# Near keys' relative values in one unit of 2-query blocks on four column tiles, in place of four units of 4-query blocks

**Profiler page.** One profiled execution on the slowest core, in us unless ns is written; L12 is line 12 of the kernel. 1 busy time (PEld: TensorE's weight loads), 2 busy tenths in 40 slices (PEclk: granted clock), 3 DMA queues, 4 the chain that ended last, 5 costly groups with the idle time before them and its releaser, 6 DMA issues. The chain is left out here.

```text
span 2380.6 us, 49031 instructions
## 1 busy us (share of the span) xinstructions
PE 2282.5 (96%) x19244; PEld 1182.6 (50%) x19244; DVE 1906.6 (80%) x3711; ACT 1429.9 (60%) x2720; POOL 600.4 (25%) x355
## 2 busy tenths in 40 slices
PE   7989999999999999999999999999999997999997
PEld 3515544444444444444444454444444444666665
DVE  6777888888888888888888888888888725999996
ACT  3406666666666666666666666666666673444442
POOL 5502222323322222222222222232332220111111
PEclk9959999999999999999999999999999998999999
DMA  5733533332333343433332333333222221111110
GB/s 157 199 88 91 138 85 93 94 95 83 92 92 92 97 110 96 108 99 96 92 93 84 99 98 85 92 97 92 83 83 84 76 77 43 45 44 44 47 50 20
DMA packets 275667, 210.43 MB, mean 88 GB/s; under 512 B 17058, under 2 KB 266628, under 8 KB 275332
## 3 DMA queue, kind: packets, MB, share of 16 engines
q1 hardware_dynamic: 274308, 203.37, 30.9%
q0 software_dynamic: 1152, 4.19, 0.6%
HBM read 113.35 MB, written 93.34 MB: 87 GB/s over the span
## 5 line engine op out<-in xcount | busy, mean ns | idle before, releaser
L1118 DVE TENSOR_REDUCE amax<-psA 128x1 f32<-128x512 f32 x2048 | 1300.5, 683 | 274.2 <-PE psA L828 270.1
L1085 ACT ACTIVATE probs<-psS 128x512 f32<-128x512 f32 x1792 | 927.3, 610 | 378.9 <-PE psS L936 378.9
L828 PE MATMUL psA<-keys,queries 96*128 96x512 bf16 x2048 | 772.0, 390 | 3.1 <-DVE amax L1118 1.9
L936 PE MATMUL psS<-queries,keys 102*128 102x512 bf16 (+7 forms) x2176 | 604.2, 342 | 0.1
L850 PE MATMUL psC<-probs,vals 128*32 128x512 f32 (+7 forms) x4352 | 475.0, 524 | 0.5 <-ACT probs L1085 0.5
L786 POOL TENSOR_TENSOR band_probs<-band_probs,side 128x2048 f32<-128x2048 f32 x64 | 288.9, 4534 | 515.6 <-PE psC L948 515.6
L828 PEld LDWEIGHTS psA<-keys,queries 96*128 96x128 bf16 x2048 | 195.3, 97 | 319.8 <-DVE amax L1118 179.3
L936 PEld LDWEIGHTS psS<-queries,keys 102*128 102x128 bf16 (+1 forms) x2176 | 205.9, 98 | 184.4 <-ACT rel_scores L1064 29.9
L1080 ACT ACTIVATE band_probs<-psS 128x512 f32<-128x512 f32 x256 | 153.0, 598 | 152.2 <-PE psS L925 152.0
L850 PEld LDWEIGHTS psC<-probs,vals 128*32 128x32 f32 (+1 forms) x4352 | 89.1, 102 | 193.8 <-ACT probs L1085 137.5
L1442 PE MATMUL psG<-w_gate_up_T,f_xqT 128*128 128x352 f32 x512 | 160.4, 467 | 0.9 <-ACT f_xqT L1496 0.9
(11 more groups left out here) (161 smaller groups left out, 2014.3 us busy)
## 6 DMA issues: line engine op xcount, KB each, us to landing
rel_skew<-rel_scores SPq DMA_DIRECT2D x32, 2048.0 KB, 7.5
rel_near<-rel_skew SPq DMA_DIRECT2D x64, 1024.0 KB, 8.2
keys<-k_ring SPq DMA_DIRECT2D x48, 256.0 KB, 5.8
queries<-q_parts SPq DMA_DIRECT2D x192, 64.0 KB, 2.4
ctx_d<-rden SPq DMA_DIRECT2D x32, 256.0 KB, 2.3
ctx_in<-ctx_d SPq DMA_DIRECT2D x32, 256.0 KB, 2.7
q_parts<-parts SPq DMA_DIRECT2D x16, 384.0 KB, 3.0
k_ring<-parts SPq DMA_DIRECT2D x12, 384.0 KB, 3.3
```

The lines of the kernel that those rows point to most:

```text
L828: t.matmul(small("M", m, n), qs[0:NR, qb, h, u * P:(u + 1) * P], keys[0:NR, par, h, c0:c0 + NQ], start=True, stop=True).then_inc(small_rea ...
L936: ins = t.matmul(bank[:, o:o + k], keys[0:nr, par, h, c0:c0 + P], qs[0:nr, qb, h, q0:q0 + k], start=True, stop=True, skip_group_check=True)
L1085: ins = a.activation(probs[:, n % 4, half], src, ACT.Exp)
L1118: v.reduce_max(amax[:, pair, k:k + 1], small("M", m, n), AX.X).then_inc(small_taken, 1)
```

**Old kernel.**

| what | before |
|---|---|
| time, median of 3 runs | 2383.76 us (2382.85 to 2384.37) |
| the profiled execution | 2382.3 us, span in the trace 2380.6 us |
| TensorE matmul busy | 2282.5 us (96%), 19244 instructions |
| TensorE weight load busy | 1182.6 us (50%) |
| VectorE busy | 1906.6 us (80%) |
| ScalarE busy | 1429.9 us (60%) |
| GpSimd busy | 600.4 us (25%) |
| granted TensorE clock, mean | 0.981 of 2.4 GHz |

**Reference program.**

```python
idx = jnp.arange(s)
dist = jnp.clip(idx[None, :] - idx[:, None], -R, R) + R      # R = 64
pe_k = rel_emb_k[dist]
pe_v = rel_emb_v[dist]
...
score = einsum('bhqd,bhkd->bhqk', q, k) + einsum('bhqd,qkd->bhqk', q, pe_k)
attn = softmax(score, axis=-1)
ctx = einsum('bhqk,bhkd->bhqd', attn, v) + einsum('bhqk,qkd->bhqd', attn, pe_v)
```

**Patch.** The near keys' relative values come as one unit of 64 matmuls on 4 column tiles of 32, each for 2 queries, in place of four units of 8 matmuls on 2 column tiles of 64, each for 4 queries. The unit fills one whole bank of the ring, with one mask of 512 elements per partition and one fold. `ORDER` is rewritten around it: P stands once, in step 8, and F once, in step 10; one M each leaves steps 1, 4 and 6, and one each comes to steps 3, 7 and 10; D stands earlier in step 1, and B directly behind the near values (V of step 2).

```diff
-                ch.link(v.tensor_add(c.mask_q[:], c.mask_v[:, 0:4], c.mask_v[:, 4:8]))
+                ch.link(v.tensor_reduce(c.mask_q[:], c.mask_v[:].rearrange("p (j q) -> p q j", q=2), AX.X, ALU.add))
...
 ORDER = (
-    "SMSMVMSMSMMM", "SMSMMSMMSMMD", "SMSMVMMBSSM", "SMSSMSVM",
-    "SMSSMSMVRM", "SMSSMSVRM", "SMSSMSMVRM", "SMSSMSVRM",
-    "SMSSMSMVPM", "SMSSMSMVPM", "SMSSMSMVFPM", "SMSSMSMVPM",
-    "SMSSMSVFM", "SMSSMSVMT", "SMSSMSVM", "SMSSMSVM",
+    "SMSMVMSMSMMM", "SMSMMSDMSMM", "SMSMMVBSMSM", "SMSMSMSVM",
+    "SMSSMSVRM", "SMSSMSVRM", "SMSSMSVRM", "SMSMSMSVRM",
+    "SMSMSMSVPM", "SMSMSMSVM", "SMSMSMSMVFM", "SMSMSMSVM",
+    "SMSSMSVM", "SMSSMSVMT", "SMSSMSVM", "SMSSMSVM",
 )
...
-        relp = sb("rel_products", [P, 2, NQ])
+        relp = sb("rel_products", [P, NQ])
...
-                def positions(k):
-
-                    slot_free("P", it, k)
-                    if k == 0:
-                        pe.wait_ge(band_mixed, it + 1)
-                    src = band[:, 0].rearrange("p h u (b q) -> p (h u) b q", q=4)
-                    for r in range(4):
-                        for side in range(2):
-                            block = 8 * k + 2 * r + side
-                            y = P - 4 - 4 * block
-                            ins = t.matmul(small("P", it, k)[64 * side:64 * side + 64, r * 64:(r + 1) * 64].rearrange("p (x q) -> p x q", q=4),
-                                           c.tv[:, y:y + 4, :].rearrange("p y d -> p (y d)"), src[:, :, block, :],
+                def positions():
+
+                    slot_free("P", it)
+                    pe.wait_ge(band_mixed, it + 1)
+                    src = band[:, 0].rearrange("p h u (b q) -> p (h u) b q", q=2)
+                    for r in range(16):
+                        for part in range(4):
+                            block = 4 * r + part
+                            y = P - 2 - 2 * block
+                            ins = t.matmul(small("P", it)[32 * part:32 * part + 32, r * 32:(r + 1) * 32].rearrange("p (x q) -> p x q", q=2),
+                                           c.tv[:, y:y + 2, :].rearrange("p y d -> p (y d)"), src[:, :, block, :],
                                            start=True, stop=True, skip_group_check=True)
                     ins.then_inc(small_ready, 1)
 
-                def fold_positions(cc):
-
-                    pe.wait_ge(small_taken, taken("P", it, 2 * cc + 1))
-                    for side in range(2):
+                def fold_positions():
+
+                    pe.wait_ge(small_taken, taken("P", it))
+                    for part in range(4):
                         for h in range(HG):
-                            src = relp[:, cc % 2, :].rearrange("p (h u r q) -> p h u r q", h=HG, u=CH, q=4)[:, h]
-                            out = psC[32 * h:32 * h + 32, :].rearrange("p (u c r s q) -> p u c r s q", u=CH, c=2, r=8, s=2)
-                            t.matmul(out[:, :, cc, :, side, :], c.fold[:, side, :], src, start=False, stop=False, skip_group_check=True)
+                            src = relp[:].rearrange("p (h u r q) -> p h u r q", h=HG, u=CH, q=2)[:, h]
+                            out = psC[32 * h:32 * h + 32, :].rearrange("p (u r s q) -> p u r s q", u=CH, r=16, s=4)
+                            t.matmul(out[:, :, :, part, :], c.fold[:, part, :], src, start=False, stop=False, skip_group_check=True)
...
-                def mask_positions(k):
-                    ready("P", it, k)
-                    cc, r0 = k // 2, k % 2 * 4
-
-                    v.tensor_tensor(relp[:, cc, :].rearrange("p (x r q) -> p r x q", r=8, q=4)[:, r0:r0 + 4],
-                                    small("P", it, k)[:, 0:DREL].rearrange("p (r x q) -> p r x q", r=4, q=4),
-                                    c.mask_q[:, None, None, :].broadcast_to([P, 4, APAIRS, 4]), ALU.mult).then_inc(small_taken, 1)
+                def mask_positions():
+                    ready("P", it)
+
+                    v.tensor_tensor(relp[:].rearrange("p (x r q) -> p r x q", r=16, q=2),
+                                    small("P", it).rearrange("p (r x q) -> p r x q", r=16, q=2),
+                                    c.mask_q[:, None, None, :].broadcast_to([P, 16, APAIRS, 2]), ALU.mult).then_inc(small_taken, 1)
```

More of the change, by code:

```diff
@@ L399, in masks @@
                 dve.wait_ge(k_masks, 3)
-                ch.link(v.tensor_add(c.mask_q[:], c.mask_v[:, 0:4], c.mask_v[:, 4:8]))
+                ch.link(v.tensor_reduce(c.mask_q[:], c.mask_v[:].rearrange("p (j q) -> p q j", q=2), AX.X, ALU.add))
                 ch.link(v.tensor_reduce(c.head[:], c.ident[:].rearrange("p (h c) -> p h c", h=HG)[:, :, 0:HD], AX.X, ALU.add))
                 ch.link(v.memset(c.fold[:], 0.0))
-                for half in range(2):
-                    rows = slice(64 * half, 64 * half + 64)
-                    ch.link(v.tensor_reduce(c.fold[rows, half, 0:HD], c.ident[rows].rearrange("p (g d) -> p d g", d=HD), AX.X, ALU.add))
+                for part in range(4):
+                    rows = slice(32 * part, 32 * part + 32)
+                    ch.link(v.tensor_reduce(c.fold[rows, part, 0:HD], c.ident[rows].rearrange("p (g d) -> p d g", d=HD), AX.X, ALU.add))
             moments(0)
@@ L510, in __init__ @@
         self.mask_v = sb("mask_v", [P, 8])
-        self.mask_q = sb("mask_q", [P, 4])
+        self.mask_q = sb("mask_q", [P, 2])
         self.head = sb("head_rows", [P, HG])
-        self.fold = sb("fold", [P, 2, 32])
+        self.fold = sb("fold", [P, 4, 32])
         self.tv = sb("tv", [P, P, HD])
@@ L545 @@
 SEQ = UNITS + RUNITS
-PSTEP = 8
 ORDER = (
-    "SMSMVMSMSMMM", "SMSMMSMMSMMD", "SMSMVMMBSSM", "SMSSMSVM",
-    "SMSSMSMVRM", "SMSSMSVRM", "SMSSMSMVRM", "SMSSMSVRM",
-    "SMSSMSMVPM", "SMSSMSMVPM", "SMSSMSMVFPM", "SMSSMSMVPM",
-    "SMSSMSVFM", "SMSSMSVMT", "SMSSMSVM", "SMSSMSVM",
+    "SMSMVMSMSMMM", "SMSMMSDMSMM", "SMSMMVBSMSM", "SMSMSMSVM",
+    "SMSSMSVRM", "SMSSMSVRM", "SMSSMSVRM", "SMSMSMSVRM",
+    "SMSMSMSVPM", "SMSMSMSVM", "SMSMSMSMVFM", "SMSMSMSVM",
+    "SMSSMSVM", "SMSSMSVMT", "SMSSMSVM", "SMSSMSVM",
 )
@@ L624, in small_slots @@
                 elif kind == "P":
-                    add("P", it, step - PSTEP)
+                    add("P", it)
                 elif kind in "DB" and it:
@@ L991, in iteration @@
                         elif kind == "P":
-                            positions(step - PSTEP)
+                            positions()
                         elif kind == "F":
-                            fold_positions((step - PSTEP) // 2 - 1)
+                            fold_positions()
                         elif kind == "D":
@@ L1181, in iteration @@
                         elif kind == "P":
-                            mask_positions(step - PSTEP)
+                            mask_positions()
                         elif kind == "D" and not first:
```

**Forecast.** VectorE was taken to set the pace where the change acts. Per iteration, 1.0 us of its work plus about 0.5 us of waits, less 0.5 us for the block, times 32 gave 32 us: forecast 2352 us, range 2326 to 2382.

**After the run.** The edit hardly moved the run time (-0.45%).

The changed kernel takes 2372.22 us (median of five runs, 2370.87 to 2376.86), against 2383.76 us before: a ratio of 0.9955 with a 95% interval of 0.994 to 0.9969. It is faster by 11.5 us, where 32 us were forecast.

A forecast was written before the change was run, and what follows sets the result against it.

The forecast's parts named there:

- the multiplication by 32: Whole kernel: about 1.0 us gained an iteration, times 32 iterations, gives 32 us; faster by over 0.2% had chance 0.79.
- The gain of one iteration: Per iteration: 1.0 us on VectorE plus about 0.5 us of waits, less 0.5 us for the block, leaves about 1.0 us.
- 1.0 us less work on VectorE: VectorE, per iteration: four masks of 0.422 us go (1.69 us), one over 512 elements of about 0.69 us comes.
- 0.5 us of waits that go: Per iteration: three ring waits and one of the two separate folds go, about 0.5 us of waits saved.
- 0.5 us that the unit costs: Near-key block: TensorE about 2 us, no dearer than before; VectorE idles perhaps 0.7 us; 0.5 us charged in the sum.
- 15 ns a pass: TensorE's block of 128 weight passes: a pass with 32 columns takes near 15 ns, so about 2 us in all.
- one maximum's worth, 0.7 us, leave step 1: Step 1: one maximum moves out into step 10, so step 1 loses about 0.7 us of VectorE's work.
- steps 8 to 11 fall by 0.3 us: Steps 8 to 11: with one maximum moved in, they lose only about 0.3 us of VectorE's work.
- The way to the other side: Near-key block: passes cost no less than 26 ns, block 3.4 us, VectorE starves over 2 us; about 2400 us; slower: 0.11.

**Why the prediction was right in its direction and wrong in its size.**

**The main cause of the outcome: TensorE waits for code.** The change makes an undisturbed iteration 0.84 us shorter (55.63 against 56.47 us), worth 0.84 x 32 = 27 us; only 11.5 us arrived. In six iterations TensorE stood for 1.7 to 3.9 us in steps 8 and 9 without a semaphore to wait for, which cost 21.7 us in the profiled execution. All six stops stand at an edge between two blocks of code (193 instructions past a multiple of 256), and each ends 1.3 to 1.5 us after a packet of code has ended. The unit's 256 instructions, 128 passes and their weight loads, run in 1.4 us, just after the store of 2 MB of relative scores is issued; in one such iteration TensorE passed the edge before at 1049.4 us, and the next packet of code started only at 1053.4. With the store and the two loads behind it cut to a sixteenth (the near keys then use old relative scores), the changed kernel took 2354.97 us in place of 2372.22, while the kernel before gained only 2.4 us by the same cut (2381.5 us); that puts the loss at about 15 us. With the transfers whole and the unit moved behind them, to step 14, the kernel took 2358.97 us without a stop, though its undisturbed iterations are 0.2 us longer. So neither the burst nor the traffic alone does it, but the two together.

The Trainium skill, page "Runtime: NRT & Kernel Launch", section "Instruction fetch mechanics", says that an engine's sequencer fetches its code by a DMA queue of its own in blocks of 16 KiB, 256 instructions, and that the cost of crossing a block is mostly hidden. The trace agrees on the blocks (16 packets more for 4096 instructions more); hidden they were not here, where a stop cost up to 3.9 us.

**The step that failed: the multiplication by 32.** The prediction worked out a gain of 1.0 us for one iteration and took all 32 as equal, 32 us. It had no term for the code that a burst of short instructions consumes, in steps in which the DMA engines were 91% busy by the same row of the profile from which it took the engines' busy times. That missing term measured about 15 us.

**The gain of one iteration came near, in part by luck.** It was put together from 1.0 us less work on VectorE, 0.5 us of waits that go, and 0.5 us that the unit costs. VectorE's work fell by 1.00 us (one mask of 692 ns for four of 422). The waits did not go: between 400 and 1900 us TensorE's weight loads for the ring waited 207 us for VectorE before and 256 after. Nor did the unit cost anything: its weight loads take 1.43 us in place of 2.2. The errors of these two terms cancel. The unit's 15 ns a pass was said to lie between two rows that stand at 26 and 20 ns a load, which it does not; it measured 11 ns.

**The new order was a cost and was booked as none.** The prediction had one maximum's worth, 0.7 us, leave step 1, and steps 8 to 11 fall by 0.3 us all the same. Step 1 did fall by 0.85 us; but by the medians of the steps, steps 8 to 11 did not fall at all (14.25 against 14.20 us). With the unit alone, in the order of before, they fell to 13.10 us, whole iterations were 1.23 us shorter than before, and the kernel took 2362.91 us. The unit was thus worth more than forecast and the order took about 0.4 us of it back: what left steps 1, 4 and 6 is more than paid again in steps 3, 7 and 8 to 10.

**The way to the other side** was that a pass of 32 columns costs no less than the 26 ns of one with 128, and that VectorE starves over 2 us under the block. Neither came: 11 ns a pass, and 12.8 us of VectorE's idle time before 26 masks, of which 4.6 us are one of the stops. In step 8 VectorE had maxima, of the ring's filled banks and of the relative scores, to work on under the block; with the unit moved to step 14 it idled about 2 us before each mask, and that kernel was the faster one all the same.

**What stays open.** Why a packet of code that is due during the store starts some 4 us late, while the store still runs, was not tried; nor were the store and the two loads behind it cut apart, so that it is the store is read from the records alone (before the six stops the packet started 4.6 to 6.1 us after the store's issue, and the store lands in about 9). In the old order three of the six stops did not come: in those iterations the packet of code started 0.5 to 2.3 us after the store's issue and not 4.6 to 6.1 us; what let it in early is read from the records and was not tried either. The order was moved as a whole, so what D, B and each maximum are worth apart is not shown.

**What to carry to other kernels.**

Code is a stream that data can hold up: here packets of code that fell due during a 2 MB store started about 4 us late. Before putting many short matmuls in one place, look at what the DMA queues do there, and look in the trace for engine gaps that end at "issue" in the middle of a group of ready instructions; count whether such gaps stand a whole number of blocks apart. A burst of 256 instructions belongs beside quiet queues. And test a reordering apart from the cheaper unit that it comes with: here the unit was the gain, and the reordering lost part of it.

**What the runs showed of the hardware that was not expected.**

A store of 2 MB, landing in about 9 us, kept a packet of TensorE's code waiting for about 4 us (TensorE passed the edge before it at 1049.4 us, it started at 1053.4), although the two are on different queues. TensorE stopped at the very next edge, 256 instructions on.

A stop of 3 us also cost clock: the granted clock went from 1.00 to a mean of 0.69 over the 5.5 us behind it, and the same 512-column matmul stands at 0.63 us in place of 0.39.

On four column tiles the weight loads of float32 passes of 32 columns with 32 weight columns took 1.43 us for 128, 11 ns each, where those of 64 columns on two tiles took 0.55 us for 16, 34 ns each: the same columns in all, 1.43 us in place of 2.2.
